# One attention stage on one core: VectorE's sixteen own-share operations in one run instead of two halves

## The chip, the core and the metric

The kernel runs on one core of a Trainium2 chip. The metric is the device time of one execution in microseconds, the median of the runs shown. TensorE (PE) multiplies matrices into the PSUM memory, VectorE (DVE), ScalarE (ACT) and GpSimd (POOL) work element by element, SyncE (SP) issues DMAs. Each engine has its own instruction queue, taken in order, and the queues wait for one another by semaphores.

## The reference, cut to what matters

The program is a chain of eight blocks (four attentions or mixers, four feed-forward blocks), each added to x after a layer norm. The change touches the first of them alone, which is this, for x of 2 x 1024 x 128 with 16 heads of 64:

```python
q, k, v = per-head projections of layer_norm(x), q scaled by 64 ** -0.5
attn = softmax(q @ k.T, causal)                      # per batch and head, 1024 x 1024
out = attn @ v
adj = clip(attn + eye(n), 0.0, 1.0)
deg = sum(adj, -1)
feats = v
for l in range(2):
    h = (adj @ (feats @ gnn_w[l] + gnn_b[l])) / deg
    feats = gelu(h + feats)
out = out + feats @ lin_w + lin_b
return layer_norm(heads_joined(out) @ Wo, gamma_out)
```

A row of attn sums to one, so with a the element on the diagonal (the row's own share) clip makes that element one, and deg is 2 - a. Each row's own share is thus needed by itself.

## The kernel before, in words

`l0_attention` works in sixteen units: eight pairs of heads for each of two batches. Each of five engine programs has the same frame, `for_units`: a part that prepares the first unit, then `body(g, prev, nb)` eight times for each batch (the middle six in a hardware loop), with a tail behind each batch. `body(g)` finishes unit g and, beside that, prepares and scores unit u = g + 1. The order of the instructions on each engine is written out by hand in `body` and `scores`; nothing else plans it. Work on 1024 rows is cut in two halves of 512 (argument c), and the causal score matrix in 8 row tiles of 128 (it). A unit's twenty groups of transposed score tiles (n = 0 to 19) are put from PSUM (two banks `tr`) into the SBUF tile E by two engines: the even ones by ScalarE, the odd ones by VectorE (`turn_out`).

What the steps of the change touch, in the order of a unit:

- TensorE (L837): `attend(g, 0)`, then `composite(u)` (L638), `turn` 11, `project` of the queries into `ring[0]`, then a wait for `comp_hi` and `comp_lo` (L851, L852), `turn` 12 and 13 (L697), the keys into `ring[1]`, `turn` 14 to 17, `product1(g, 0)` (L743), `turn` 18 and 19, `values(u, 0)`, `attend(g, 1)` (L706), `turn_f` (L769), `product1(g, 1)`, `turn_f`, `values(u, 1)`, and then the scores of unit u. `turn` 13 also waits for VectorE's `turn_out` 11, which frees its bank. `product1(g, 1)` waits for ScalarE's `keep_ut(g, 1)`.
- ScalarE (L588): `keep_ut(g, 0)`, `keep_comp(u)` (L469, signals `comp_hi`), the put-downs of the queries, the transposes and the keys, `gelu2` of the unit, `gelu1(g, 0)` (L520), which waits for VectorE's sum S of half 0, then `keep_ut(g, 1)` (L506) and the put-downs of the values.
- VectorE (L1035): `own_share(g, 0)` takes eight own shares (4 row tiles, 2 heads): each is one multiplication of a 128 x 128 tile of E by the identity with the row sums as a second output (L958, which the trace shows as two instructions). `own_factors(g, 0)` (L967 to L969) makes 1 / deg and the share's weight in `small` out of them. `composite_lo(u)` (L917) writes the small remainder of the joined weights, for which TensorE waits at L852. After the put-downs 11, 13, 15, 17 and 19 and the two large remainders `keep_q_lo` (L921) and `keep_k_lo` (L925) come `own_share(g, 1)` and `own_factors(g, 1)`. `out1(g, c)` multiplies the product by 1 / deg (`scaled`, L973) and adds GpSimd's T (L986): that is S.
- GpSimd (L420): `own_part(g, c)` makes T of half c with one product (L378) and one sum (L381); it waits for `own_factors(g, c)`. In front of `own_part(g, 0)` it ends the unit before with `shares` (L372) and `out2` (L404).
- SP (L342) loads the weights of the next unit and waits for `w_lo` and `comp_ready` only.

Of the kernel before, what the change touches and what calls it, by code (L numbers as in the profile page):

```python
# [39 lines left out]
def wait(eng, sem, value):  # L40

    if not (isinstance(value, int) and value <= 0):
        eng.wait_ge(sem, value)
# [133 lines left out]
def l0_attention(nc, d, x, xnT, ident, norm):  # L177

    with ExitStack() as ctx:
# [131 lines left out]
        def wait_turned(eng, u, n):  # L311

            eng.wait_ge(turned_act, u * NK + (n + 1) // 2)
            if n > 1:
                eng.wait_ge(turned_dve, u * NK + n // 2)
# [593 lines left out]
        def _(dve):  # L909
# [5 lines left out]
            def composite_lo(u):  # L915
                dve.wait_ge(comp_hi, u + 1)
                dve.tensor_tensor(WL[:, 3 * P:4 * P], tr[0][:, 0:P], WH[:, 3 * P:4 * P], ALU.subtract).then_inc(comp_lo, 1)  # L917

            def keep_q_lo(u):
                dve.wait_ge(q_hi, u + 1)  # L920
                dve.scalar_tensor_tensor(QL[:, :], ring[0][:, :], SCALE0, QH[:, :], ALU.mult, ALU.subtract).then_inc(q_lo, 1)  # L921

            def keep_k_lo(u):
                dve.wait_ge(k_hi, u + 1)
                dve.tensor_tensor(KL[:, :], ring[1][:, :], KH[:, :], ALU.subtract).then_inc(k_lo, 1)  # L925
# [22 lines left out]
            def turn_out(u, n):  # L948
                dve.wait_ge(turned, u * NG + (n + 1))
                dst, src = turned_to(n)  # L950
                dve.tensor_copy(dst, src).then_inc(turned_dve, 1)  # L951

            def own_share(g, c):
                for it in range(4 * c, 4 * c + 4):
                    wait_turned(dve, g, through[it])
                    for h in range(2):
                        wait(dve, own_done, g * 2 * ST + 2 * it + h - 1)
                        dve.scalar_tensor_tensor(scrap[:, h, :], E[:, h, ecol[it]:ecol[it] + P], 1.0, ident[:, :], ALU.mult, ALU.mult,  # L958
                                                 accum_out=own[:, it, h:h + 1]).then_inc(own_done, 1)

            def own_factors(g, c):
                step = Count(dve_step, g * UNIT + (4 + 2 * c))
                s = slice(8 * c, 8 * c + 8)
                a = own[:, 4 * c:4 * c + 4, :].rearrange("p a b -> p (a b)")
                dve.wait_ge(own_done, g * 2 * ST + (8 * c + 8))
                wait(dve, s2a_done, g * 2)
                step.then_wait(dve, dve.tensor_scalar(small[:, 1, s], a, -1.0, 2.0, ALU.mult, ALU.add))  # L967
                step.then_wait(dve, dve.reciprocal(small[:, 0, s], small[:, 1, s]))
                dve.tensor_scalar(small[:, 2, s], small[:, 0, s], -1.0, 1.0, ALU.mult, ALU.add).then_inc(small_ready, 1)  # L969
# [6 lines left out]
            def set_own(g, c):  # L976
                for jt in range(4 * c, 4 * c + 4):
                    tile = E[:, :, ecol[jt]:ecol[jt] + P]
                    dve.copy_predicated(tile, ident[:, :].bitcast(I32).unsqueeze(1).broadcast_to([P, 2, P]),
                                        spread(one[:, 0:2], [P, 2, P])).then_inc(own_set, 1)  # L980

            def out1(g, c):
                scaled(S, g, c, p1_ready, s1a_done)
                dve.wait_ge(s1a_done, g * 2 + (c + 1))
                dve.wait_ge(t1_done, g * 2 + (c + 1))
                dve.tensor_tensor(heads8(S, c), heads8(S, c), heads8(T, c), ALU.add).then_inc(s1_done, 1)  # L986
# [6 lines left out]
            def scores(u, g):  # L993
                more, second = u is not None, g is not None
                if more:
                    row_low(u, 0, 1)
                if second:
                    set_own(g, 1)
                if more:
                    row_share(u, 0)  # L1000
                    row_share(u, 1)
                    row_low(u, 2)
                    row_low(u, 3)
                    row_share(u, 2)
                    turn_out(u, 1)
                    row_low(u, 4)
                    row_share(u, 3)
                    row_low(u, 5)
                    turn_out(u, 3)
                    row_low(u, 6)  # L1010
                    row_share(u, 4)
                    row_low(u, 7)
                    turn_out(u, 5)
                    row_low(u, 8)
                    row_share(u, 5)
                    row_low(u, 9)
                    turn_out(u, 7)
                    row_low(u, 10)
                    row_share(u, 6)
                    row_low(u, 11)  # L1020
                if second:
                    out2(g, 0)
                if more:
                    turn_out(u, 9)
                    row_share(u, 7)
                if second:
                    out2(g, 1)
# [6 lines left out]

            def body(g, prev, nb):  # L1035
                u, more = g + 1, nb is not None
                own_share(g, 0)
                own_factors(g, 0)
                if more:
                    composite_lo(u)  # L1040
                turn_out(g, 11)
                turn_out(g, 13)
                if more:
                    keep_q_lo(u)
                turn_out(g, 15)
                turn_out(g, 17)
                turn_out(g, 19)
                if more:
                    keep_k_lo(u)
                own_share(g, 1)  # L1050
                own_factors(g, 1)
                out1(g, 0)
                set_own(g, 0)
                out1(g, 1)
                scores(u if more else None, g)
# [4 lines left out]
            def last(b):  # L1060
# [19 lines left out]
                assert step.n - start == LAST  # L1080

            for_units(dve, first, body, tail, last)
TWO_PI_PARTS = (6.28125, 0.0019353071795864769)
ROUND = 1.5 * 2.0 ** 23
# [2184 lines left out]
```

## Time and profile before

| what | value |
|---|---|
| median of 3 runs | 1899.44 us (1897.34 to 1900.21) |
| profiled execution, and its span | 1901.28 us, 1899.5 us |
| TensorE matmul busy, mean granted clock | 1440.9 us (76%), 0.875 |
| VectorE busy | 1236.0 us (65%) |
| ScalarE busy | 912.5 us (48%) |
| GpSimd busy | 791.0 us (42%) |
| own-share operations, L958 (256 of them) | 96.6 us busy, 438 ns each on average, 272 to 2007 ns |

Times in the trace count from the start of the span; one profiled execution is shown, and the time of an execution is a little more than its span. The first attention lies between about 30 and 1000 us. Busy shares are means over eight blocks of the program with different limits, so they say little about this one. An instruction's duration includes the time for which it is held out of a memory port; an idle time in brackets stands behind the instruction that ended it, with the engine and line that released it. The granted clock is that of TensorE, as a share of 2.4 GHz: 0.50 is 1.2 GHz.

### The profile page before, as it was taken

What the parts mean: (1) busy time and instruction counts of PE and PEld (TensorE: products, weight loads), DVE (VectorE), ACT (ScalarE), POOL (GpSimd) and SP (SyncE); (2) the same over time, 40 slices, a digit from 0 to 9 for tenths busy, and PEclk for the clock granted to TensorE, in tenths of its full rate; (3) what the DMA queues carried; (4) which work ended last, traced back from release to release, by engine and by line L of the source; (5) the groups of instructions that cost most, each with busy time, mean ns of one, the idle gap of its engine ahead of it and who ended that gap; (6) DMA issues with size and microseconds to landing.
All of it is one profiled execution on the core that took longest, in us unless ns stands there. A gap on an engine that the chain in (4) does not pass through costs nothing. (4 is left out here: it accounts for less than half of the span.)

```text
span 1899.5 us, 26892 instructions
## 1 busy us (share of the span) xinstructions
PE 1440.9 (76%) x8265; PEld 922.4 (49%) x8265; DVE 1236.0 (65%) x2921; ACT 912.5 (48%) x1871; POOL 791.0 (42%) x565
## 2 busy tenths in 40 slices
PE   2788998888988898888885896955339466767676
PEld 2455555555565555555562564634327322222466
DVE  4667666666556666666638643567653589999744
ACT  2666666666735675665634521322102175545234
POOL 1455555455515554445520010000014209999445
PEclk8999999999999999999997875977559778989868
DMA  1000000000000000000000000000701212322112
GB/s 55 7 7 6 0 6 6 6 6 6 1 6 7 7 0 6 6 6 6 0 1 13 7 1 7 17 15 2 221 13 33 66 44 89 105 87 85 47 48 84
DMA packets 42752, 53.71 MB, mean 28 GB/s; under 512 B 8561, under 2 KB 30218, under 8 KB 42418
## 3 DMA queue, kind: packets, MB, share of 16 engines
q1 hardware_dynamic: 39922, 47.10, 8.0%
q0 software_dynamic: 2752, 5.65, 1.2%
q8 instruction: 39, 0.64, 0.1%
q14 instruction: 39, 0.32, 0.1%
HBM read 43.08 MB, written 9.26 MB: 28 GB/s over the span
## 5 line engine op out<-in xcount | busy, mean ns | idle before, releaser
L372 POOL TENSOR_TENSOR l0a_A<-l0a_A,l0a_share 128x1024 f32<-128x1024 f32 (+6 forms) x128 | 218.8, 1710 | 180.6 <-DVE l0a_share L946 180.4
L490 ACT ACTIVATE l0a_A<-l0a_ring,l0a_low 128x512 f32<-128x512 f32 (+3 forms) x384 | 217.9, 578 | 102.0 <-DVE l0a_low L939 84.6
L697 PE MATMUL l0a_tr<-main_ident,l0a_A 128*128 128x128 f32 x1152 | 172.9, 290 | 61.4 <-DVE l0a_WL L917 37.4
L697 PEld LDWEIGHTS l0a_tr<-main_ident,l0a_A 128*128 128x128 f32 x1152 | 138.5, 149 | 105.7 <-issue 95.6
L936 DVE TENSOR_REDUCE l0a_low_part<-l0a_ring 128x2 f32<-128x1024 f32 (+3 forms) x128 | 130.5, 1021 | 87.9 <-PE l0a_ring L676 86.7
L951 DVE COPY l0a_E<-l0a_tr 128x512 f32<-128x512 f32 (+1 forms) x160 | 101.6, 635 | 113.8 <-PE l0a_tr L697 113.7
L2875 PE MATMUL mx_ysum<-mx_hst,main_ident 128*128 128x512 f32 x256 | 131.8, 648 | 41.2 <-POOL mx_hst L2994 33.5
L3009 POOL TENSOR_TENSOR mx_dBu<-mx_XI,mx_BB 128x1024 f32<-128x1024 f32 x64 | 139.5, 2208 | 48.8 <-DVE mx_DT L3049 48.8
L501 ACT ACTIVATE l0a_E<-l0a_tr 128x512 f32<-128x512 f32 (+1 forms) x160 | 89.9, 562 | 130.9 <-PE l0a_tr L697 130.9
L706 PE MATMUL l0a_agg<-l0a_E,l0a_F 128*64 128x512 f32 (+3 forms) x768 | 144.4, 498 | 0.7 <-ACT l0a_U L516 0.7
L2978 ACT ACTIVATE mx_dA<-mx_DT,mx_A 128x512 f32<-128x512 f32 x128 | 88.3, 690 | 96.0 <-DVE mx_hst L3097 95.9
L706 PE MATMUL l0a_agg<-l0a_E,l0a_VH 128*64 128x512 f32 (+3 forms) x768 | 130.9, 490 | 0.8 <-ACT l0a_E L501 0.8
L378 POOL TENSOR_TENSOR l0a_T<-l0a_VW,l0a_small 128x512 f32<-128x512 f32 x32 | 33.4, 1043 | 207.8 <-DVE l0a_small L969 207.8
L676 PE MATMUL l0a_ring<-l0a_KH,l0a_QH 64*128 64x512 f32 (+3 forms) x384 | 83.6, 432 | 34.8 <-ACT l0a_A L490 26.1
L2875 PEld LDWEIGHTS mx_ysum<-mx_hst,main_ident 128*128 128x128 f32 x256 | 50.9, 206 | 106.4 <-POOL mx_hst L2994 51.7
L958 DVE SCALAR_TENSOR_TENSOR l0a_scrap<-l0a_E,main_ident 128x128 f32<-128x128 f32 x256 | 96.6, 438 | 0.5 <-DVE l0a_scrap L958 0.2
L165 PE MATMUL n_turned<-main_ident,n_xn 128*128 128x128 f32 x96 | 25.8, 455 | 91.7 <-DVE n_xn L135 91.7
L706 PEld LDWEIGHTS l0a_agg<-l0a_E,l0a_VH 128*64 128x64 f32 x768 | 52.7, 137 | 75.5 <-issue 65.9
L3097 DVE TENSOR_TENSOR_SCAN mx_hst<-mx_dA,mx_hst,mx_dBu 128x512 f32<-128x512 f32 x64 | 81.9, 1279 | 4.0 <-DVE mx_hst L3097 0.5
L676 PEld LDWEIGHTS l0a_ring<-l0a_KH,l0a_QH 64*128 64x128 f32 x384 | 36.0, 184 | 94.2 <-ACT l0a_A L490 67.4
L3097 DVE TENSOR_TENSOR_SCAN mx_hst<-mx_dA,mx_dBu 128x512 f32<-128x512 f32 x64 | 76.8, 1199 | 2.5 <-PE mx_ysum L2875 2.5
L706 PEld LDWEIGHTS l0a_agg<-l0a_E,l0a_F 128*64 128x64 f32 x768 | 46.8, 136 | 63.9 <-issue 57.4
(508 smaller groups left out, 3563.6 us busy)
## 6 DMA issues: line engine op xcount, KB each, us to landing
mx_BB<-mx_brows SPq DMA_DIRECT2D x32, 512.0 KB, 3.6
l0a_wp<-in_wqkv SPq DMA_DIRECT2D x17, 192.0 KB
moe_rows<-moe_XR SPq DMA_DIRECT2D x2, 1032.0 KB
moe_Wg<-in_f_wg SPq DMA_DIRECT2D x8, 256.0 KB, 5.6
moe_Wu<-in_f_wu SPq DMA_DIRECT2D x8, 256.0 KB, 5.7
moe_Wd<-in_f_wd SPq DMA_DIRECT2D x8, 256.0 KB, 5.9
moe_Y<-rt_zeros SPq DMA_DIRECT2D x2, 1024.0 KB, 10.6
e_back<-moe_Y SPq DMA_DIRECT2D x8, 256.0 KB, 4.4
```

What stands on the lines that cost most here:

```text
L372: pool.tensor_tensor(a, a, spread(share[:, it, 0:heads], [P, heads, w]), ALU.mult).then_inc(shared, 1)
L490: act.activation(A[:, it % 3, h, c0:c0 + n], pair(k % 2)[:, h, 0:n], ACT.Exp, bias=low[:, it, h:h + 1], accum_out=s).then_inc(exp_done, 1)
L501: act.activation(dst, src, ACT.Copy).then_inc(turned_act, 1)
L676: mm = pe.matmul(out[:, h, 0:c1 - c0], a[hi(h), it * P:(it + 1) * P], b[hi(h), c0:c1], start=a is QH and b is KH, stop=a is QL and c1 <= i ...
L697: mm = pe.transpose(tr[n % 2][:, at:at + P], A[:, it % 3, h, t * P:(t + 1) * P], ident[:, :])
L706: mm = pe.matmul(agg[cols, lo - 512 * c:512], feats[:, jt, cols], E[:, h, at + lo:at + top], start=(jt == 0), stop=(jt == 4 * c + 3), skip ...
L936: dve.tensor_reduce(low_part[:, it - 4, :, r], src, AX_X, ALU.max, negate=True).then_inc(low_part_done, 1)
L951: dve.tensor_copy(dst, src).then_inc(turned_dve, 1)
L958: dve.scalar_tensor_tensor(scrap[:, h, :], E[:, h, ecol[it]:ecol[it] + P], 1.0, ident[:, :], ALU.mult, ALU.mult, accum_out=own[:, it, h:h ...
L2875: mm = pe.matmul(ysum[h][:, c * 512:(c + 1) * 512], ident[:, :], hst[:, k % DEEP, c * 512:(c + 1) * 512], start=(n == 0), stop=(n == NS - ...
L3009: pool.tensor_tensor(dBu[:, k % DEEP, :], du_of(h, b), BB[:, q % 3, :], ALU.mult).then_inc(dBu_ready, 1)
L3097: dve.tensor_tensor_scan(hst[:, k % DEEP, half], dA[:, half], dBu[:, k % DEEP, half], hst[:, k % DEEP, 511:512] if c else 0.0, ALU.mult, A ...
```

## The change

In VectorE's `body`, `own_share(g, 0)` and `own_factors(g, 0)` move from the top to behind `keep_k_lo(u)`. There all sixteen own-share operations of the unit follow one another, and the two `own_factors` follow them. No operation is added or taken away, no semaphore and no other engine's order is changed.

```diff
             def body(g, prev, nb):
                 u, more = g + 1, nb is not None
-                own_share(g, 0)
-                own_factors(g, 0)
                 if more:
                     composite_lo(u)
                 turn_out(g, 11)
...
                 turn_out(g, 19)
                 if more:
                     keep_k_lo(u)
+                own_share(g, 0)
                 own_share(g, 1)
+                own_factors(g, 0)
                 own_factors(g, 1)
                 out1(g, 0)
                 set_own(g, 0)
```

## Rows read from the trace of the kernel before

**Rows 1.** Waits of the stretch 20 to 1000 us: us in total, times, longest

```profile
PE l0a_tr L697 <- DVE l0a_WL L917: 37.4, 12, 3.3
```

**Rows 2.** Timeline of ScalarE, one unit: start, duration, instruction, idle before, releaser

```profile
296.51 0.27 ACT L469 ACTIVATE l0a_WH<-l0a_tr 128x128 fp32r<-128x128 f32 x1
...
312.35 0.63 ACT L520 ACTIVATE l0a_F<-l0a_S 128x512 f32<-128x512 f32 x1 [3.24 <-DVE l0a_S L986]
...
313.67 0.60 ACT L506 ACTIVATE l0a_UT<-l0a_agg 128x512 f32<-128x512 f32 x1 [0.69 <-PE l0a_agg L706]
```

**Rows 3.** Timeline of VectorE, the same unit

```profile
294.20 1.92 DVE L958 SCALAR_TENSOR_TENSOR l0a_scrap<-l0a_E,main_ident 128x128 f32<-128x128 f32 x1
...
296.06 1.36 DVE L958 SCALAR_TENSOR_TENSOR l0a_scrap<-l0a_E,main_ident 128x128 f32<-128x128 f32 x1
...
299.28 0.29 DVE L917 TENSOR_TENSOR l0a_WL<-l0a_tr,l0a_WH 128x128 fp32r<-128x128 f32 x1
...
307.09 1.21 DVE L925 TENSOR_TENSOR l0a_KL<-l0a_ring,l0a_KH 128x1024 fp32r<-128x1024 f32 x1
...
308.22 0.28 DVE L958 SCALAR_TENSOR_TENSOR l0a_scrap<-l0a_E,main_ident 128x128 f32<-128x128 f32 x1
...
310.04 0.17 DVE L967 TENSOR_SCALAR l0a_small<-l0a_own 128x8 f32<-128x8 f32 x1
...
311.30 1.01 DVE L986 TENSOR_TENSOR l0a_S<-l0a_S,l0a_T 128x512 f32<-128x512 f32 x1
...
315.51 0.69 DVE L973 TENSOR_TENSOR l0a_S<-l0a_prod,l0a_small 128x512 f32<-128x512 f32 x1 [0.74 <-PE l0a_prod L743]
```

**Rows 4.** Timeline of TensorE, the same unit; the last row from the last unit

```profile
296.53 0.40 PE L649 MATMUL l0a_ring<-l0a_XH,l0a_WL 128*128 128x512 f32 x1
...
300.01 1.06 PE L697 MATMUL l0a_tr<-main_ident,l0a_A 128*128 128x128 f32 x8 [3.08 <-DVE l0a_WL L917]
...
313.55 0.66 PE L769 MATMUL l0a_tr<-main_ident,l0a_S 128*128 128x128 f32 x4
314.32 1.16 PE L743 MATMUL l0a_prod<-l0a_gnn_lin,l0a_UT 128*128 128x128 f32 x8
...
943.44 4.66 PE L697 MATMUL l0a_tr<-main_ident,l0a_A 128*128 128x128 f32 x18 [4.39 <-DVE l0a_E L951]
```

**Rows 5.** Timeline of GpSimd, the same unit

```profile
294.08 1.90 POOL L372 TENSOR_TENSOR l0a_A<-l0a_A,l0a_share 128x1024 f32<-128x1024 f32 x1
295.93 1.34 POOL L404 TENSOR_TENSOR l0a_S<-l0a_S,l0a_F1B 128x512 f32<-128x512 f32 x1
...
300.55 1.29 POOL L381 TENSOR_TENSOR l0a_T<-l0a_T,l0a_VB 128x512 f32<-128x512 f32 x1
...
310.73 1.04 POOL L378 TENSOR_TENSOR l0a_T<-l0a_VW,l0a_small 128x512 f32<-128x512 f32 x1 [8.89 <-DVE l0a_small L969]
```

**Rows 6.** Timelines of GpSimd and VectorE at the start of the stage

```profile
30.06 0.10 POOL L351 MEMSET l0a_one<- 128x2 f32 x1 [29.54 <-POOLq L89]
...
30.27 0.23 DVE L912 CAST l0a_mask<-l0a_maskf 128x128 bf16<-128x128 f32 x1 [2.23 <-POOL l0a_one L351]
```

**Rows 7.** Stretches of 8 us: us, PE busy (instructions), granted clock, DMA share, GB/s

```profile
410.30:418.30 8.00, 6.79 (x40) 0.79 0.00 0
...
602.30:610.30 8.00, 6.99 (x31) 0.60 0.00 0
```

**Rows 8.** Timeline of VectorE, the remainder of five more units

```profile
133.03 0.29 DVE L917 TENSOR_TENSOR l0a_WL<-l0a_tr,l0a_WH 128x128 fp32r<-128x128 f32 x1
...
354.15 0.29 DVE L917 TENSOR_TENSOR l0a_WL<-l0a_tr,l0a_WH 128x128 fp32r<-128x128 f32 x1
...
466.90 0.28 DVE L917 TENSOR_TENSOR l0a_WL<-l0a_tr,l0a_WH 128x128 fp32r<-128x128 f32 x1
...
602.32 0.29 DVE L917 TENSOR_TENSOR l0a_WL<-l0a_tr,l0a_WH 128x128 fp32r<-128x128 f32 x1
...
885.30 0.29 DVE L917 TENSOR_TENSOR l0a_WL<-l0a_tr,l0a_WH 128x128 fp32r<-128x128 f32 x1
```

## The prediction

> **What bounds the kernel now.** The first attention takes the first 1000 us or so of the span and runs sixteen units (one pair of heads of one batch each), one after another on every engine. I read the waits first: the largest one of TensorE in this stage is its transposes waiting for VectorE's small remainder `composite_lo`, 37.4 us in twelve units [rows 1]. Then I laid the timelines of the four engines for one unit side by side, the unit whose remainder starts at 299.28.
>
> The reader is to see three things there. First, the head of the unit: ScalarE has written what the remainder needs at 296.51 + 0.27 = 296.78 [rows 2], but VectorE is at its first eight own-share operations, started at 294.20, two of which last 1.92 and 1.36 us instead of 0.28, and reaches the remainder only at 299.28 [rows 3]. TensorE ends its projection at 296.93 and stands 3.08 us until 300.01 [rows 4]. Second, why those two are long: GpSimd runs 294.08 to 295.98 and 295.93 to 297.27 [rows 5], and each of the two ends about 0.1 us behind one of these, so VectorE was held out. Third, the middle: from 300.01 TensorE runs without a gap worth the name to `turn_f` (L769, ends 314.21) and straight on to `product1` at 314.32; before that product ScalarE puts down `UT` at 313.67, where it had waited 0.69 us for TensorE itself [rows 2, 4]. So today a unit is bound by VectorE at its head and by TensorE behind it; ScalarE's gelu, which waits 3.24 us for VectorE's sum S [rows 2], is not the last to be ready.
>
> **The head.** The change takes eight own-share operations and the three small ones of `own_factors` from in front of the remainder. VectorE then waits for ScalarE alone: the remainder can start at about 296.85 (296.78 and a wake-up), 2.43 us before 299.28. TensorE's transposes followed the remainder's start by 300.01 - 299.28 = 0.73 us and do so at 297.58, with 0.65 us of idle instead of 3.08. The put-down of transposes 11 that frees the other bank stands right behind the remainder, as now. All that follows up to `keep_k_lo` is a chain among TensorE, ScalarE and VectorE that begins with these transposes; I find nothing in it that is tied to another time, so it moves by 2.43 us as a whole: `keep_k_lo` from 307.09 to 304.66 [rows 3], the end of `turn_f` from 314.21 to 311.78.
>
> **The run of sixteen.** From `keep_k_lo` to the first own-share operation are 1.13 us (307.09 to 308.22), so the run starts at 305.79. Eight operations take 1.82 us to the first operation of `own_factors` (308.22 to 310.04) [rows 3]; GpSimd has nothing to do then, and none is long. Eight more add 8 x 0.21 = 1.70, so `own_factors(0)` starts at 305.79 + 3.52 = 309.31. The 2.7 us that the two held-out operations lost (1.92 + 1.36 - 2 x 0.28) go.
>
> What is late next is GpSimd's part T of half 0. Today it is made far ahead, in the shade of the transposes (the sum at 300.55 [rows 5]); now it can't start before `own_factors(0)` is done. GpSimd's product follows the start of `own_factors` by 310.73 - 310.04 = 0.69 us [rows 3, 5], so it starts at 310.00; the sum follows by 1.04 + 0.08, at 311.12, and takes 1.29 [rows 5]: T(0) is ready at 312.41. VectorE's `own_factors(1)` and its first `scaled` (about 1.3 us from 309.85) lie beside that and cost nothing; VectorE then waits about 1.2 us.
>
> And T(0) is no longer the last that GpSimd has: its product of half 1 is released already and follows at once. GpSimd starts an instruction about 0.05 us before the end of the one in front (294.08 + 1.90 = 295.98 against 295.93 [rows 5]); VectorE wakes about 0.11 us behind GpSimd's end (30.06 + 0.10 against 30.27 [rows 6]). So the product of half 1 runs from 312.36 to 313.40 with the SBUF to itself, and VectorE's sum S(0) is held out as it is today, where the sum started at 311.30, GpSimd's product ended at 311.77 and the sum at 312.31, 0.54 behind it [rows 3, 5]. That gives an end at 313.94. Bounds: 312.52 + 0.69 = 313.21 if VectorE comes first, 313.94 + 0.3 if GpSimd's next sum gets in as well; I take 313.94, the form that the rows show.
>
> Against today's 312.31 that is 1.63 later, although the head came 2.43 earlier. ScalarE: gelu at 313.98, `keep_ut` half a microsecond behind it at 314.49 against 313.67, so TensorE's `product1` at 314.32 + 0.82 = 315.14. **0.82 us more per unit**, as long as the clock of TensorE is the same. The rest of half 1 hides: VectorE stood 0.74 us before `scaled` of half 1 [rows 3], which waits for that same product.
>
> The Trainium skill ("SBUF — State Buffer", section "Who interferes with whom") says that a VectorE instruction with two SBUF inputs and a GpSimd instruction that reads SBUF exclude each other, and that "Issue order, not op shape, decides who blocks." The sum S(0) that ends 0.54 behind GpSimd agrees. By that rule the term hangs on a race that no row of this kernel shows, GpSimd's next product against VectorE's wake-up; if VectorE wins, the first rival below holds.
>
> **The clock.** TensorE's idle of about 3 us moves: from in front of the transposes to in front of `product1`, where it now lasts from 311.78 to 315.14, 3.36 us. In the thirteen units that are neither first of a batch nor the last, the idle of about 3.1 us was followed ten times by a granted clock of 0.50 for some microseconds: eight show 0.79 over 8 us, as 410.30 does, and two about 0.60, as 602.30 [rows 7]; three stayed at 1.00. From remainder to remainder a unit without a fall takes 354.15 - 299.28 = 54.87 us. The six units from 133.03 to 466.90 hold three falls and take 333.87, 4.65 over 6 x 54.87, so 1.55 for a fall; the five from 602.32 to 885.30 hold four and a long one, 282.98, 8.63 over, so 2.43 for the long one [rows 3, 8]. Before: 8 x 1.55 + 2 x 2.43 = 17.3 us. After: the idle is a little longer, and what follows it (product, `turn_f`, the values of the next unit) is as dense as the transposes and feeds ScalarE's next put-downs at once, so a fall costs as much. I take 13 falls in 15 units, 20.2 us. Bounds: none, and 15 with some long ones (26 us).
>
> **Firsts and last.** The two units that begin a batch have the same head and run; I count them as the others. The last unit has no remainder: there TensorE waits 4.39 us for the put-down that stands behind the own-share operations [rows 4]. That comes forward by some 4 us, and GpSimd's T(0) gives half back: an estimate of 2 us won.
>
> **Sum.** 15 x 0.82 = +12.3; falls 20.2 - 17.3 = +2.9; last unit -2: **+13.2 us**. The profiled execution took 1901.28 us (span 1899.5), 1.84 over the median of 1899.44; on the median this is 1912.6, on a profiled execution about 1914.5. Nothing else moves: no DMA is issued by the moved steps, and SP's weight loads wait for other things.
>
> **Rivals.**
> VectorE first: S(0) starts before GpSimd's product of half 1 and ends at 313.21. Then `keep_ut` is at 313.76, 0.09 late; the idle is 314.41 - 311.78 = 2.63 us. 15 x 0.09 + 9 falls x 1.55 - 17.3 - 2 = -4.0: 1895.4, on the faster side. It decides at GpSimd's gap between its two halves: above some 0.17 us VectorE wins. For it: GpSimd has three waits to step over there. Against: at 295.93 it had a wait in front too and lost nothing. Chance 0.15.
> No falls: the idle now lies between two dense stretches and the clock stays up. 12.3 - 17.3 - 2 = -7.0: 1892.4. For it: three units of thirteen did so. Against: ten did not, and the idle grows. Chance 0.10.
> Slack: the 0.82 us are swallowed further on, as by ScalarE before its exponentials. 20.2 - 17.3 - 2 = +0.9: 1900.3. Against: the values of the next unit wait behind `product1` on TensorE, and ScalarE waits for them. Chance 0.14.
> The head stays: the change does not bring the transposes forward, since they wait for something else too. Then the run alone is paid, 15 x (0.82 + 2.43) = +49: 1948. Against: every row of that wait names the remainder. Chance 0.04.
>
> **How the numbers follow.** The forecast has 0.57; its own range, 6 to 15 falls and the bounds of S(0), is 1903 to 1920. Together 1892 to 1920 leaves out half of the case without falls and a little of the first rival below, and the last rival and some of the forecast above. This kernel's measurement tells about 0.2% (3.8 us) from no change. Faster by more: 0.20 (no falls, half of the first rival, a little of slack). Within: 0.22. Slower: 0.58.
>
> **What would show it.** Right: TensorE's idle in front of the transposes 0.6 to 0.7 us; own-share operations all near 0.28 us; GpSimd idle from its last `out2` to the run, then four instructions in one piece; VectorE's S(0) near 1.5 us long; ScalarE's wait for S about 7 us; TensorE idle 3.3 us in front of `product1` of half 1, the low clock behind it and not in the transposes. Units of 55.7 us at full clock and 57.2 with a fall. Wrong: S(0) at 0.69 us, or `product1` no later than before against the remainder of the unit in front, or units below 55.

## The result, and the profile after

The changed kernel takes **1922.16 us** (median, 1913.54 to 1925.39), the kernel before 1899.83 us in the same comparison (1897.34 to 1903.24): a ratio of 1.0109, 95% interval 1.0073 to 1.0146. So it is slower, as forecast, but by 22.3 us and not by 13.2, and the time lies above the predicted range. The profiled execution took 1921.89 us, with a span of 1920.1 against 1899.5.

The waits of the stretch from 20 to 1040 us (us in total, times, longest). ScalarE's gelu waits 117.9 us for the sum S (53.6 in before), and a new wait of TensorE has appeared, `product1` for `UT`. TensorE's wait for VectorE's remainder, which led the list [rows 1], is down to 7.4 us; the remainder now waits for ScalarE instead.

```profile
ACT l0a_F L520 <- DVE l0a_S L986: 117.9, 16, 8.8
...
PE l0a_prod L743 <- ACT l0a_UT L506: 54.6, 16, 4.3
...
DVE l0a_WL L917 <- ACT l0a_WH L469: 36.9, 15, 2.5
...
PE l0a_tr L697 <- DVE l0a_WL L917: 7.4, 12, 0.7
```

Now one unit, the one whose remainder starts at 308.15, beside the unit of [rows 2 to 5]. VectorE first (start, duration, instruction, idle before and releaser):

```profile
308.15 0.29 DVE L917 TENSOR_TENSOR l0a_WL<-l0a_tr,l0a_WH 128x128 fp32r<-128x128 f32 x1 [2.53 <-ACT l0a_WH L469]
...
315.97 1.22 DVE L925 TENSOR_TENSOR l0a_KL<-l0a_ring,l0a_KH 128x1024 fp32r<-128x1024 f32 x1
317.10 0.28 DVE L958 SCALAR_TENSOR_TENSOR l0a_scrap<-l0a_E,main_ident 128x128 f32<-128x128 f32 x1
...
320.64 0.17 DVE L967 TENSOR_SCALAR l0a_small<-l0a_own 128x8 f32<-128x8 f32 x1
...
321.69 0.71 DVE L969 TENSOR_SCALAR l0a_small<-l0a_small 128x8 f32<-128x8 f32 x1
...
323.82 1.44 DVE L986 TENSOR_TENSOR l0a_S<-l0a_S,l0a_T 128x512 f32<-128x512 f32 x1 [0.83 <-POOL l0a_T L381]
```

The remainder waits for ScalarE alone, and from the first own-share operation to `own_factors(0)` the sixteen take 3.54 us with none held out (two were held out before, [rows 3]). GpSimd's four instructions run in one piece:

```profile
321.33 1.04 POOL L378 TENSOR_TENSOR l0a_T<-l0a_VW,l0a_small 128x512 f32<-128x512 f32 x1 [12.76 <-DVE l0a_small L969]
322.45 1.27 POOL L381 TENSOR_TENSOR l0a_T<-l0a_T,l0a_VB 128x512 f32<-128x512 f32 x1
323.68 1.04 POOL L378 TENSOR_TENSOR l0a_T<-l0a_VW,l0a_small 128x512 f32<-128x512 f32 x1
324.80 1.59 POOL L381 TENSOR_TENSOR l0a_T<-l0a_T,l0a_VB 128x512 f32<-128x512 f32 x1
```

Its product of half 1 starts at 323.68, 0.14 us ahead of VectorE's sum S(0) at 323.82, and the sum, 0.69 us where it is alone, ends 0.54 behind that product. ScalarE and TensorE of the same unit:

```profile
307.85 0.27 ACT L469 ACTIVATE l0a_WH<-l0a_tr 128x128 fp32r<-128x128 f32 x1
...
325.30 0.63 ACT L520 ACTIVATE l0a_F<-l0a_S 128x512 f32<-128x512 f32 x1 [7.32 <-DVE l0a_S L986]
325.84 0.58 ACT L506 ACTIVATE l0a_UT<-l0a_agg 128x512 f32<-128x512 f32 x1
```

```profile
308.88 1.06 PE L697 MATMUL l0a_tr<-main_ident,l0a_A 128*128 128x128 f32 x8 [0.63 <-DVE l0a_WL L917]
...
322.41 0.66 PE L769 MATMUL l0a_tr<-main_ident,l0a_S 128*128 128x128 f32 x4
326.47 2.08 PE L743 MATMUL l0a_prod<-l0a_gnn_lin,l0a_UT 128*128 128x128 f32 x8 [3.40 <-ACT l0a_UT L506]
...
992.75 1.13 PE L743 MATMUL l0a_prod<-l0a_gnn_lin,l0a_U 128*128 128x128 f32 x8 [0.87 <-ACT l0a_T L533]
```

TensorE's idle in front of the transposes is 0.63 us instead of 3.08 [rows 4], and the one in front of `product1` is 3.40 instead of none. That product takes 2.08 us instead of 1.16: the granted clock is at its lower level when it starts. The last row, the first product of the output layer, closes the first attention; I use its start as an end mark below. The clock in stretches of 8 us, and of 1 us from the first of these products on (columns as in [rows 7]):

```profile
325.40:333.40 8.00, 6.61 (x36) 0.57 0.00 0
696.80:704.80 8.00, 7.49 (x48) 0.79 0.00 0
753.90:761.90 8.00, 7.39 (x62) 1.00 0.00 0
...
325.40:326.40 1.00, 0.00 (x0) 0.51 0.00 0
...
331.20:332.20 1.00, 1.00 (x8) 0.50 0.00 0
332.30:333.30 1.00, 0.68 (x10) 1.00 0.00 0
```

The reader is to see two kinds of fall. In the unit of 326.47 the clock drops to 0.50 (1.2 of 2.4 GHz) at 325.42, a microsecond before the product, and stays there for 6.8 us (0.57 over the 8 us). In the unit whose product starts at 696.84 it lasts 3.4 us (0.79, so 0.21 x 8 / 0.5). In the thirteen units whose idle was followed by a fall, five falls were short and eight long; two units (753.90) had none. In before, eight were short and two long [rows 7]. These counts are those of the profiled execution: one of the four runs of the changed kernel took 1913.54 us at a mean granted clock of 0.875, the other three 1921.89 to 1925.39 at 0.864 to 0.867, so the mix differs from run to run.

### The profile page after: what moved, and what is told of

The parts are those of the page before. It is cut to its first block and busy times, and to the rows that moved or that the text cites. A ratio compares the mean times of both kernels' runs of the same rounds, so it can differ in the third digit from the quotient of the medians.

```text
span 1920.1 us, 26893 instructions
## 1 busy us (share of the span) xinstructions
PE 1451.0 (76%) x8265; PEld 934.9 (49%) x8265; DVE 1213.0 (63%) x2921; ACT 909.6 (47%) x1871; POOL 788.7 (41%) x565
## 5 line engine op out<-in xcount | busy, mean ns | idle before, releaser
L697 PE MATMUL l0a_tr<-main_ident,l0a_A 128*128 128x128 f32 x1152 | 162.6, 278 | 22.5 <-ACT l0a_E L501 9.1
L697 PEld LDWEIGHTS l0a_tr<-main_ident,l0a_A 128*128 128x128 f32 x1152 | 129.8, 142 | 64.4 <-issue 52.6
L933 DVE TENSOR_REDUCE l0a_low<-l0a_ring 128x2 f32<-128x256 f32 (+1 forms) x64 | 52.8, 825 | 53.9 <-PE l0a_ring L680 53.9
L743 PE MATMUL l0a_prod<-l0a_gnn_lin,l0a_UT 128*128 128x128 f32 x256 | 45.5, 334 | 54.6 <-ACT l0a_UT L506 54.6
```

The source lines that it names most:

```text
L697: mm = pe.transpose(tr[n % 2][:, at:at + P], A[:, it % 3, h, t * P:(t + 1) * P], ident[:, :])
```

## The experiments

My theory was that the step in the chain is as forecast (0.82 us per unit), and that the rest comes from longer falls of the clock. The rival: the chain itself had grown more than that, by about 1.4 us per unit, and the falls cost what they did before. The first two kernels take the falls away, on either side, by transposes into a bank that nobody reads just then; they are needless work that fills TensorE's idle.

**warm_after**: the changed kernel with 24 such transposes ahead of `product1` of half 1.

```diff
                 if third:
                     turn_f(g, 0)
+                for k in range(24):
+                    pe.transpose(tr[1][:, (k % 4) * P:(k % 4 + 1) * P], ident[:, :], ident[:, :])
                 product1(g, 1)
```

> The changed kernel, with 24 needless transposes of the identity (about 0.12 us each, 2.9 us) on TensorE in the idle stretch of 3.4 us in front of product1 of half 1; they go to a bank that is free there. Theory (the excess over the forecast is TensorE's clock: 5 short and 8 long low stretches in the fifteen units, about 7.8 + 20.6 = 28 us): the clock stays at 1.00 there, every unit takes about 55.6 us from remainder to remainder, and the time is about 1922 - 28 = 1894 us (1888 to 1900). Rival (the low clock is a by-product of a stretch in which TensorE waits anyway, and the cost is the longer chain alone): the clock stays up but the time stays at 1915 to 1925.

Measured: 1893.41 us (1889.52 to 1895.18), 0.9966 of before (0.9952 to 0.998). The remainders of two neighbouring units, and the clock around a filled product:

```profile
299.69 0.29 DVE L919 TENSOR_TENSOR l0a_WL<-l0a_tr,l0a_WH 128x128 fp32r<-128x128 f32 x1 [2.53 <-ACT l0a_WH L469]
355.40 0.29 DVE L919 TENSOR_TENSOR l0a_WL<-l0a_tr,l0a_WH 128x128 fp32r<-128x128 f32 x1 [2.53 <-ACT l0a_WH L469]
```

```profile
313.90:321.90 8.00, 7.11 (x64) 1.00 0.00 0
```

```profile
318.04 1.16 PE L743 MATMUL l0a_prod<-l0a_gnn_lin,l0a_UT 128*128 128x128 f32 x8 [0.77 <-ACT l0a_UT L506]
...
965.94 1.13 PE L743 MATMUL l0a_prod<-l0a_gnn_lin,l0a_U 128*128 128x128 f32 x8 [0.87 <-ACT l0a_T L533]
```

The unit takes 55.7 us at full clock, the 55.7 that the prediction named, and the whole loss is gone and more. The chain is as forecast; the rival is out.

**warm_before**: the kernel before with 20 such transposes in its own idle, ahead of transposes 12. A wait of TensorE comes with them, for the bank to be free.

```diff
                     project(u, ring[0], 0, nb, q_ready)
+                    wait(pe, s2a_done, g * 2)
+                    for k in range(20):
+                        pe.transpose(prod[:, (k % 4) * P:(k % 4 + 1) * P], ident[:, :], ident[:, :])
                     pe.wait_ge(comp_hi, u + 1)
                     pe.wait_ge(comp_lo, u + 1)
```

> The kernel before, with 20 needless transposes of the identity (2.4 us) on TensorE in its idle stretch of 3.1 us in front of transposes 12; they go to the product's bank, which is free there. Theory: the ten falls of the thirteen middle units go, 17.3 us by the intervals between remainders, and the time is about 1882 us (1878 to 1888), every middle unit at 54.9. Rival (clock as a by-product): 1895 to 1903.

Measured: 1885.42 us (1883.31 to 1885.92), 0.9929 (0.9912 to 0.9945). Two neighbouring remainders, and the end mark:

```profile
298.48 0.29 DVE L920 TENSOR_TENSOR l0a_WL<-l0a_tr,l0a_WH 128x128 fp32r<-128x128 f32 x1
353.33 0.29 DVE L920 TENSOR_TENSOR l0a_WL<-l0a_tr,l0a_WH 128x128 fp32r<-128x128 f32 x1
```

```profile
956.18 1.13 PE L743 MATMUL l0a_prod<-l0a_gnn_lin,l0a_U 128*128 128x128 f32 x8 [0.87 <-ACT l0a_T L533]
```

Every middle unit takes the 54.9 us that a unit of before takes when it has no fall. The two kernels are each other's control: in the middle units the chain alone stands between them. The last unit is another matter: there warm_before, like before, keeps an idle of 4.4 us and a long fall behind it, and warm_after has neither. The clock in the last unit of warm_before, then of warm_after:

```profile
927.50:935.50 8.00, 7.22 (x34) 0.57 0.01 2
```

```profile
936.00:944.00 8.00, 5.98 (x42) 1.00 0.01 2
```

**late1**: the changed kernel with the factors of half 1 put behind VectorE's sum of half 0, so that GpSimd has nothing to start on when that sum becomes ready. This is the first rival of the prediction, made to happen.

```diff
                 own_factors(g, 0)
-                own_factors(g, 1)
                 out1(g, 0)
+                own_factors(g, 1)
                 set_own(g, 0)
```

> The changed kernel, with own_factors of half 1 behind out1 of half 0, so that GpSimd's product of half 1 can't run in front of VectorE's sum S of half 0. Theory (0.7 us of each unit is that product holding out the sum): S of half 0 lasts 0.69 us instead of 1.44, keep_ut comes 0.7 us earlier, a unit without a fall takes about 54.8 us, TensorE's idle is 2.7 us and the clock falls less often; 1885 to 1905 us. Rival (the run of sixteen and GpSimd's late T alone set the end, GpSimd's second product is hidden): within 5 us of the changed kernel, 1917 to 1927.

Measured: 1898.37 us (1889.13 to 1903.94), 0.9989 (0.997 to 1.0008). Two neighbouring remainders, and the sum of a later unit:

```profile
191.14 0.29 DVE L917 TENSOR_TENSOR l0a_WL<-l0a_tr,l0a_WH 128x128 fp32r<-128x128 f32 x1 [2.53 <-ACT l0a_WH L469]
246.03 0.29 DVE L917 TENSOR_TENSOR l0a_WL<-l0a_tr,l0a_WH 128x128 fp32r<-128x128 f32 x1 [2.53 <-ACT l0a_WH L469]
...
317.91 0.69 DVE L986 TENSOR_TENSOR l0a_S<-l0a_S,l0a_T 128x512 f32<-128x512 f32 x1 [1.95 <-POOL l0a_T L381]
```

Stretches of 10 us around `product1` of two units, without a fall and with one, and of the first unit of the second batch:

```profile
207.70:217.70 10.00, 8.46 (x70) 1.00 0.00 0
262.60:272.60 10.00, 8.67 (x60) 0.83 0.00 0
...
568.70:578.70 10.00, 9.22 (x42) 0.50 0.00 1
```

Alone, the sum takes 0.69 us instead of 1.44, and a unit without a fall 54.89 (246.03 - 191.14) instead of 55.7: this one hold-out by GpSimd is as large as the whole step of the chain. TensorE's idle shrinks to 2.6 us. Of the twelve units with an idle of 2.5 to 2.7 us, nine have a short fall of 3.4 us (0.83 over 10 us: 0.17 x 10 / 0.5), three have none, and none has a long one. The first unit of the second batch, with an idle of 3.1 us, has a fall of 10.2 us. The loss is gone. Moving the same sixteen operations costs nothing measurable once that race is decided the other way.

**halves**: the changed kernel with the factors of half 0 between the two eights, so that GpSimd starts earlier and beside the second eight.

```diff
                 own_share(g, 0)
-                own_share(g, 1)
                 own_factors(g, 0)
+                own_share(g, 1)
                 own_factors(g, 1)
```

> The changed kernel with the two halves put down in their own order behind the last put-down and both remainders: own_share(0), own_factors(0), own_share(1), own_factors(1). Theory (the late T and GpSimd's port set the end of S): T of half 0 starts 1.7 us earlier, but GpSimd then runs beside own_share(1), which it holds out, and its product of half 1 runs beside the sum S again; S of half 0 ends 0 to 0.6 us later against keep_k_lo than in the changed kernel (there 9.3 us), and the time is within 1912 to 1935 us. Rival (what costs is that T waits for the whole run of sixteen): S of half 0 ends 1.5 us earlier than in the changed kernel, and the time is 1885 to 1905 us.

Measured: 1930.73 us (1929.61 to 1931.73), 1.0155 (1.0135 to 1.0175). VectorE and GpSimd in one unit:

```profile
315.76 1.22 DVE L925 TENSOR_TENSOR l0a_KL<-l0a_ring,l0a_KH 128x1024 fp32r<-128x1024 f32 x1
...
319.42 1.17 DVE L958 SCALAR_TENSOR_TENSOR l0a_scrap<-l0a_E,main_ident 128x128 f32<-128x128 f32 x1
...
320.73 1.35 DVE L958 SCALAR_TENSOR_TENSOR l0a_scrap<-l0a_E,main_ident 128x128 f32<-128x128 f32 x1
...
324.46 1.01 DVE L986 TENSOR_TENSOR l0a_S<-l0a_S,l0a_T 128x512 f32<-128x512 f32 x1
```

```profile
319.40 1.05 POOL L378 TENSOR_TENSOR l0a_T<-l0a_VW,l0a_small 128x512 f32<-128x512 f32 x1 [11.02 <-DVE l0a_small L969]
320.52 1.42 POOL L381 TENSOR_TENSOR l0a_T<-l0a_T,l0a_VB 128x512 f32<-128x512 f32 x1
```

GpSimd starts 1.72 us sooner behind `keep_k_lo` (3.64 us instead of 5.36), and all of it is given back: two own-share operations last 1.17 and 1.35 us instead of 0.28, and S(0) ends 9.71 us behind `keep_k_lo` (325.47 - 315.76) where the changed kernel has 9.29 (325.26 - 315.97). The hold-out that the change removed at the head comes back as soon as the two engines are side by side again.

**phase**: the changed kernel with 14 needless transposes, once, ahead of the first unit. In the changed kernel's first batch the long falls came 58.03 us apart (151.34, 209.36, 267.39 and so on to 499.50) and the units were 58.14 long, seven nearly alike. I thought that the place of the falls was given from outside, so that a shift of the units against them would change the mix of long and short ones.

```diff
                 project(0, ring[1], 1, 0, k_ready)
+                for k in range(14):
+                    pe.transpose(tr[1][:, (k % 4) * P:(k % 4 + 1) * P], ident[:, :], ident[:, :])
                 values(0, 0, 0)
```

> The changed kernel with 14 needless transposes (1.7 us) once, on TensorE before the values of the very first unit; all sixteen units are as in the changed kernel. Theory (whether and for how long the clock falls depends on when the idle stretch comes on the chip's own clock, and in the profiled execution seven units in a row met it alike because a unit with a long fall takes 58.14 us and meets it alike again): the pattern of the falls changes, the seven like units do not come again in this form, and the time moves by far more than the 1.7 us added, to somewhere in 1900 to 1918 us. Rival (the length of the fall is fixed by the work in and behind the idle stretch): the first batch again takes 58.1 us a unit, and the time is 1922 + 2 = 1924 us (1916 to 1928).

Measured: 1922.19 us (1910.98 to 1927.57), 1.0101 (1.0069 to 1.0132). Remainders of neighbouring units in the first batch, then in the second:

```profile
252.09 0.29 DVE L919 TENSOR_TENSOR l0a_WL<-l0a_tr,l0a_WH 128x128 fp32r<-128x128 f32 x1 [2.53 <-ACT l0a_WH L469]
310.26 0.29 DVE L919 TENSOR_TENSOR l0a_WL<-l0a_tr,l0a_WH 128x128 fp32r<-128x128 f32 x1 [2.53 <-ACT l0a_WH L469]
...
625.21 0.29 DVE L919 TENSOR_TENSOR l0a_WL<-l0a_tr,l0a_WH 128x128 fp32r<-128x128 f32 x1 [2.53 <-ACT l0a_WH L469]
680.77 0.29 DVE L919 TENSOR_TENSOR l0a_WL<-l0a_tr,l0a_WH 128x128 fp32r<-128x128 f32 x1 [2.53 <-ACT l0a_WH L469]
```

In the profiled execution I missed, and the rival's numbers held: the first batch again has units of 58.2 us (58.17 here), the second again a mix (55.56, then 57.14, 56.70 and 58.03). But the run does not decide. Three of the six runs took 1910.98 to 1917.10 us, inside the range of my theory, and three 1927.28 to 1927.57, so the median tells little. And in the profiled execution the wanted shift is not there: its units lie 2.11 us later than in the changed kernel (remainders at 135.58 and 133.47), but so do its falls (153.44 and 151.34), and both begin 0.7 us before TensorE's work comes back. Why the falls moved along, and what lets the second batch out of the row, stays open.

**spread**: the kernel before with the eight moved operations neither in front of the remainder nor in one block, but in two groups of four behind put-downs 11 and 15, with the factors of half 0 behind 17. `own_share` gets a third argument for it, the row tiles that it is to take; that edit is left out here. It asks what the old head was worth without the new wait at the end.

```diff
-                own_share(g, 0)
-                own_factors(g, 0)
                 if more:
                     composite_lo(u)
                 turn_out(g, 11)
+                own_share(g, 0, range(2))
                 turn_out(g, 13)
...
                 turn_out(g, 15)
+                own_share(g, 0, range(2, 4))
                 turn_out(g, 17)
+                own_factors(g, 0)
                 turn_out(g, 19)
```

> The kernel before with its first eight own-share operations and own_factors of half 0 not in one place but in VectorE's idle gaps behind the remainder: four operations (0.85 us) behind put-down 11, four behind 15, own_factors (0.6 us) behind 17; half 1 as before. Theory (the head's 2.43 us are real and only GpSimd's late T spends them): T of half 0 is made beside the transposes again, TensorE keeps both gains, units of about 52.5 us without falls, 1840 to 1865 us. Rival (the head's gain is illusory because something else bounds the unit, or the put-downs that come later cost TensorE as much): 1880 to 1900.

Measured: **1843.06 us** (1841.91 to 1844.25), 0.971 of before (0.9694 to 0.9726); it beats both kernels. VectorE, GpSimd and TensorE in one unit:

```profile
285.77 0.29 DVE L917 TENSOR_TENSOR l0a_WL<-l0a_tr,l0a_WH 128x128 fp32r<-128x128 f32 x1 [2.53 <-ACT l0a_WH L469]
...
338.15 0.29 DVE L917 TENSOR_TENSOR l0a_WL<-l0a_tr,l0a_WH 128x128 fp32r<-128x128 f32 x1 [2.53 <-ACT l0a_WH L469]
```

```profile
293.62 1.28 POOL L381 TENSOR_TENSOR l0a_T<-l0a_T,l0a_VB 128x512 f32<-128x512 f32 x1
```

```profile
286.50 1.06 PE L697 MATMUL l0a_tr<-main_ident,l0a_A 128*128 128x128 f32 x8 [0.60 <-DVE l0a_WL L917]
...
300.81 1.16 PE L743 MATMUL l0a_prod<-l0a_gnn_lin,l0a_UT 128*128 128x128 f32 x8
...
913.29 1.13 PE L743 MATMUL l0a_prod<-l0a_gnn_lin,l0a_U 128*128 128x128 f32 x8 [0.87 <-ACT l0a_T L533]
```

T(0) is ready at 294.90, 5.9 us ahead of `product1`, in the shade as in before; the head is early, as in the change; neither idle of 3 us exists, and a unit takes 52.38 us. By the end mark that is 42.9 us less than warm_before (956.18 - 913.29), which has no falls in its middle units either: 15 units by 2.5 us are 37.5, and the rest I put to the last unit, whose idle of 4.39 us [rows 4] is broken up there into pieces of at most 0.83 and whose long fall is gone. The other 15.6 us of the gain are the falls of before, priced below.

## Why the prediction was wrong

The direction was right; the size was not. Step by step:

- **The head** was right: idle 0.63 us in front of the transposes, forecast 0.65. VectorE waits for ScalarE alone.
- **The run of sixteen** was right: 3.54 us, forecast 3.52.
- **T(0) as what is late next, and the race behind it,** were right. S(0) takes 1.44 us, forecast 1.42 (312.52 to 313.94). "Against: at 295.93 it had a wait in front too and lost nothing" was the right weight: GpSimd's product came first. The forecast named ScalarE's wait about 7 us (7.32) and TensorE's idle 3.36 (3.40).
- **0.82 us more per unit** was right. From the end of ScalarE's put-down for the remainder to `keep_ut` are 325.84 - 308.12 = 17.72 us, against 313.67 - 296.78 = 16.89: 0.83. In the second batch the step is smaller: units of warm_after take 55.57 us there and those of warm_before 54.95, so 0.62.
- **The last unit** came out at the forecast's size, -2.4 against -2, but by luck. From warm_before to warm_after the fifteen steps from the first remainder (32.8 in both) to the last (872.28 and 881.22) grow by 8.9 us, and the end mark by 9.8. So 0.82 us is added behind the last remainder; there stand 2.43 + 0.83 and the last unit, which so is -2.4. The put-down that TensorE waited for did come forward by some 4 us (3.95). But from the last put-down to the end of S(0) are 8.69 us instead of 4.73, so the run of sixteen and the late T(0) give back all of it, and not half. What is won is clock: warm_before has a long fall in this unit and warm_after none, and from the first to the last of these put-downs are 6.21 us instead of 8.21. The prediction had no fall there.
- **The clock is the step that failed**: "so a fall costs as much. I take 13 falls in 15 units, 20.2 us." The count was right, 13. The cost was not: eight of the thirteen were long. A unit of the changed kernel takes 55.56 us without a fall, 57.13 with a short one (1.57, forecast 1.55) and 58.14 with a long one, about 2.5 more. 5 x 1.57 + 8 x 2.5 is 27.9, and 26.8 by the end mark below. My upper bound, 26, allowed "15 with some long ones"; most were long.

The ledger, all by the start of the end mark (971.79 in before): the falls after are 992.75 - 965.94 = 26.8 us, the difference to warm_after, and the falls before 971.79 - 956.18 = 15.6, the difference to warm_before; the chain is 965.94 - 956.18 = 9.8.

| term | forecast, us | measured, us |
|---|---|---|
| chain: 15 units and the last unit | +10.3 | +9.8 |
| falls of the clock, after | +20.2 | +26.8 |
| falls of the clock, before | -17.3 | -15.6 |
| sum | +13.2 | +21.0 |

The two profiled executions differ by 20.6 us. The ratios of the timed runs give the same order with more noise: 1.0109 - 0.9966 is 27 us of falls after, 1 - 0.9929 is 13.5 before, 0.9966 - 0.9929 is 7 us of chain. So 6.6 us of the missing 7.8 are the longer falls after. The other 1.2 are loosely split: by this ledger the falls of before were counted 1.7 too high, and the chain, also 0.5 too high, takes a part of that back. If the fall in the last unit of warm_before, about 2 us, is counted with the falls of before, these are about -17.6 and the chain is +11.8, and what is missed there is the last unit.

Why they were long: I reasoned that the idle is "a little longer", 3.36 us against 3.08, and let the kind of fall stay as it was. What that leaves out shows in the stretches. In the units of these traces a fall that began 0.69 us or more before TensorE's work came back lasted 6.8 us (twice 10.2), and one that began 0.5 us or less before it, or behind it, 3.4; between the two both lengths occur, and the last units of before and warm_before, with long falls that began 0.2 and 0.4 us ahead, are exceptions. In the middle units of before only three began 0.6 us or more ahead, two of them the long ones. In the first batch of the changed kernel, where the idle is 3.40 us, seven did so in a row: because a unit with a long fall is 58.14 us long and the falls come 58.03 apart, the next unit meets its fall nearly the same way (0.69 us ahead at 151.34, 1.05 at 325.42). In halves, with an idle of 3.8 us, such a unit is 58.5 long, the lead grows by 0.5 us a unit, and behind two long falls mostly comes a short one (ten of 6.8 us or more and five of 3.4 in fifteen units). late1, with an idle of 2.6, has no long one in its middle units. How much is the longer idle and how much the length of the unit is read from these traces and was not tried by itself; why the second batch leaves the row is open, and phase, meant to show it, did not.

The rivals: "VectorE first" is what late1 is, at 1898.37, forecast 1895.4. "No falls" is warm_after's state, at 1893.41, forecast 1892.4. Their prices were right, their conditions not met. "Slack" and "the head stays" are out by the rows of the unit.

## What to carry to other kernels

Small operations that stand in front of something urgent are better laid into the gaps of their engine than moved behind it in one block: the block brought the head forward by 2.43 us and made a producer late that had been in the shade, while two groups of four in the gaps kept both (1843 us against 1922, and against 1899 before). When an idle stretch of TensorE moves or grows, price the fall of the clock behind it anew, long ones included, from the rows of both kinds. Needless transposes in the idle are a cheap way to part the clock's share of a difference from the chain's.

## What of the hardware was not expected

- Two lengths of fall, 3.4 and 6.8 us (and twice 10.2), after an idle that differs by a few tenths of a microsecond, and a row of seven units that repeats itself. The run times of kernels that meet these falls can vary widely: by 16.6 us in phase, 15 in late1 and 12 in the changed kernel, against 5.7 in warm_after, 2.6 in warm_before and 2.3 in spread. Idle alone doesn't do it: halves, with 3.8 us of it per unit, stayed within 2.1 us in four runs.
- The last small operation of `own_factors(1)` took 0.71 us at 321.69, instead of 0.17, on a tile of 128 x 8, beside GpSimd's product of 321.33 to 322.37. I had seen this hold-out only on operations with two inputs in the SBUF; this one has one. It cost nothing, since T(0) came later. The Trainium skill ("SBUF — State Buffer", section "Who interferes with whom") says that a `tensor_scalar` too can enter a mode in which it takes the pair of ports that it shares with GpSimd; the row agrees that such an operation can be held out, and shows it for one of 128 x 8.
